# A mixture-of-experts layer: TensorE's expert loop written out, its weight offsets loaded in two groups

### What does this kernel compute?

```python
h = rmsnorm(layernorm(x)) * norm_w
scores = softmax(h @ router_w.T)
topk_w, topk_ids = top_k(scores, 4)             # weights normalised to sum 1
ids = topk_ids.reshape(-1); sort_idx = argsort(ids)
xs = h[sort_idx // 4]                           # 4096 rows, sorted by expert
gu = ragged_dot(xs, w1, group_sizes)            # w1: 32 x 256 x 256
g, u = split(gu, 2, axis=-1)
ys = ragged_dot(silu(g) * u, w2, group_sizes)   # w2: 32 x 128 x 256
routed = sum over the 4 choices of (ys put back in token order) * topk_w
```

### Which lines change?

TensorE's part of the blocks no longer uses `over_blocks`: all 65 steps are written out, with constants where the loop had registers. Its eight offset registers become 34. The first 34 offsets are loaded by three instructions (12, 12 and 10 registers) in front of the blocks, behind `shared_out(3)`; the other 29 by three (12, 12 and 5) at the top of step 34, into registers that are free by then except for those that step 34's own down products still name by `b % 34` (offset 32 and 33 stay where they are). The loads once in four blocks go. `w_off` loses its padding and the memset that cleared it. The other engines keep `over_blocks`.

```diff
-OFF_PAD = 5
+HELD, AT_ONCE = 34, 12
...
-        w_off = small("w_off", [1, OFF_PAD + MAX_BLOCKS + RING], I32)
+        w_off = small("w_off", [1, MAX_BLOCKS], I32)
...
             shared_out(3)
+            offsets = [pe.alloc_register(f"offset{n}") for n in range(HELD)]
+
+            def load_offsets(a, b):
+                for n in range(a, b, AT_ONCE):
+                    some = min(AT_ONCE, b - n)
+                    pe.load(offsets[n - a:n - a + some], w_off[0:1, n:n + some])
+
+            load_offsets(0, HELD)
             pe.wait_ge(shared_ready, 4)
...
-            offsets = [pe.alloc_register(f"offset{n}") for n in range(2 * RING)]
-
-            def group(b):
-                pe.load(offsets, w_off[0:1, bass.ds(b - RING + OFF_PAD, 2 * RING)])
-
-            def offset(back):
-                return pe.snap(offsets[RING + back], min_val=0, max_val=(EXPERTS - 1) * D)
-
-            def step(b, n, r, q):
-                g = (r - (RING - 1)) % RING
-                if g == 0:
-                    group(b)
-                if n < MAX_BLOCKS:
-                    at = offset(g)
+            def offset(b):
+                return pe.snap(offsets[b % HELD], min_val=0, max_val=(EXPERTS - 1) * D)
+
+            def step(b, r, q):
+                if b == HELD:
+                    load_offsets(HELD, MAX_BLOCKS)
+                if b < MAX_BLOCKS:
+                    at = offset(b)
                     pe.wait_ge(xs_ready, b + 1)
...
-                if n >= 2:
-                    at = offset(g - 2)
+                if b >= 2:
+                    at = offset(b - 2)
...
-            group(-1)
-            over_blocks(pe, step)
+            for b in range(MAX_BLOCKS + 2):
+                step(b, b % RING, b // RING)
...
-            note(dve.memset(w_off[:, :], 0))
             link(dve.memset(x_row[:, :], 0))
...
-            dve.tensor_copy(w_off[:, OFF_PAD:OFF_PAD + MAX_BLOCKS], ps[0:1, 7, 0:MAX_BLOCKS]).then_inc(offsets_ready, 1)
+            dve.tensor_copy(w_off[:, :], ps[0:1, 7, 0:MAX_BLOCKS]).then_inc(offsets_ready, 1)
```

More of the change, by code:

```diff
@@ L902, in step @@
+            def step(b, r, q):
[3 more added lines that the diff above has]
+                    at = offset(b)
                     pe.wait_ge(xs_ready, b + 1)
                     for c in range(DC):
-                        last = pe.matmul(ps[:, n % 2, 0:D], xs_feat[:, r, c, :], w1_sb[:, bass.ds(at + c * EXPERTS * D, D)],
+                        last = pe.matmul(ps[:, b % 2, 0:D], xs_feat[:, r, c, :], w1_sb[:, bass.ds(at + c * EXPERTS * D, D)],
@@ L905, in step @@
                                          start=(c == 0), stop=(c == DC - 1))
                     last.then_inc(gate_up, 1)
-                if 1 <= n <= MAX_BLOCKS:
+                if 1 <= b <= MAX_BLOCKS:
                     pe.wait_ge(act_ready, b)
-                    pe.transpose(ps[:, 4 + (n - 1) % 2, 0:P], act_sb[:, (r - 1) % RING, :], ident[:, :]).then_inc(act_turned, 1)
-                if n + 2 < MAX_BLOCKS:
-                    turn_x(b + 2, n + 2, (r + 2) % RING, q + int(r >= RING - 2))
@@ L912, in step @@
-                if n >= 2:
-                    at = offset(g - 2)
+                    pe.transpose(ps[:, 4 + (b - 1) % 2, 0:P], act_sb[:, (r - 1) % RING, :], ident[:, :]).then_inc(act_turned, 1)
+                if b + 2 < MAX_BLOCKS:
+                    turn_x(b + 2, b + 2, (r + 2) % RING, q + int(r >= RING - 2))
+                if b >= 2:
+                    at = offset(b - 2)
                     pe.wait_ge(act_feat_ready, b - 1)
-                    pe.matmul(ps[:, 6 + n % 2, 0:D], act_feat[:, (r - 2) % RING, :], w2_sb[:, bass.ds(at, D)],
+                    pe.matmul(ps[:, 6 + b % 2, 0:D], act_feat[:, (r - 2) % RING, :], w2_sb[:, bass.ds(at, D)],
```

### What does the profiler show before the change?

The page is one execution under the profiler, slowest core; times in us unless marked ns, Lnnn a source line. Parts: engine busy times, 40 slices in busy tenths (PEclk is TensorE's granted clock), DMA queues, the critical chain, the costliest instruction groups (busy, mean ns, idle before and its releaser), DMA issues.

```text
span 391.6 us, 8832 instructions
## 1 busy us (share of the span) xinstructions
PE 330.8 (84%) x3031; PEld 224.8 (57%) x3032; DVE 234.5 (60%) x685; ACT 158.2 (40%) x304; POOL 166.0 (42%) x281
## 2 busy tenths in 40 slices
PE   8689699898988899979979898999999999999300
PEld 7256444445655446545657654588887878878100
DVE  4345578677979867778521316335555555556577
ACT  2353334334554326465557735034343343434000
POOL 5373442335464325324424443315555555555400
PEclk9989959759999959999969999999999999999755
DMA  5373649906171020052002392335545554453393
GB/s 198 107 210 112 173 145 311 288 21 227 45 248 39 29 81 29 29 171 75 29 3 53 113 285 91 96 96 162 151 144 160 146 151 152 147 157 113 97 388 127
DMA packets 41504, 52.85 MB, mean 135 GB/s; under 512 B 4736, under 2 KB 36640, under 8 KB 41472
## 3 DMA queue, kind: packets, MB, share of 16 engines
q1 hardware_dynamic: 32176, 33.77, 29.1%
q0 software_dynamic: 5328, 14.57, 10.9%
q10 hardware_dynamic: 3968, 4.07, 3.3%
HBM read 28.11 MB, written 17.86 MB: 117 GB/s over the span
## 4 chain that ended last, share of the span: by engine, by line
PE 59%; DVE 13%; issue 8%; DMA 7%; POOL 6%; ACT 4%; SPq 1%; ACTq 1%; POOLq 0%; DVEq 0%
PE ps L904 15%; PE ps L760 7%; PE ps L915 7%; PE ps L716 7%; PE ps L741 6%; DVE x_sb L1277 4%; PE ps L882 4%; PE ps L689 3%; DVE row_max L1080 3%; DMA q_stack<-neg_max 3%; POOL xs_dram L627 2%; PE ps L909 2%; PE ps L719 1%; PE ps L788 1%; PE ps L780 1%
## 5 line engine op out<-in xcount | busy, mean ns | idle before, releaser
L1080 DVE TENSOR_REDUCE row_max<-ps 128x1 f32<-128x512 f32 (+3 forms) x152 | 93.2, 656 | 19.2 <-PE ps L719 14.1
L654 POOL DMA_INDIRECT pair_dram<-ys_sb,row_i x63 | 60.4, 959 | 59.5 <-DVE row_i L1238 50.3
L716 PE MATMUL ps<-k_stack,q_stack 96*128 96x512 bf16 (+3 forms) x192 | 59.4, 365 | 10.5 <-DVE row_max L1080 9.7
L904 PE MATMUL ps<-w_sb,xs_feat 128*128 x252 | 66.0, 384 | 2.6 <-ACT xs_feat L1038 2.6
L741 PE MATMUL ps<-q_stack,k_stack 98*128 98x128 bf16 x576 | 53.3, 234 | 4.8 <-DMA q_stack<-neg_max 2.9
L904 PEld LDWEIGHTS ps<-w_sb,xs_feat 128*128 128x128 f32 x252 | 46.6, 190 | 13.5 <-issue 7.7
L741 PEld LDWEIGHTS ps<-q_stack,k_stack 98*128 98x128 bf16 x576 | 39.6, 106 | 18.0 <-issue 11.6
L1032 ACT ACTIVATE silu_sb<-ps 128x128 f32<-128x128 f32 x63 | 17.5, 278 | 64.1 <-PE ps L904 64.1
L627 POOL DMA_INDIRECT xs_dram<-h_tok,slot_i x32 | 32.4, 1013 | 17.8 <-DVE slot_i L1165 8.9
L1247 DVE COPY act_feat<-ps 128x128 f32<-128x128 f32 x63 | 18.4, 292 | 33.4 <-PE ps L909 33.4
L915 PE MATMUL ps<-w_sb,act_feat 128*128 x126 | 37.7, 382 | 0.0
(11 more groups left out here) (147 smaller groups left out, 467.6 us busy)
## 6 DMA issues: line engine op xcount, KB each, us to landing
w_sb<-in_L_ffn_w SPq DMA_DIRECT2D x8, 1024.0 KB, 6.3
xs_tok<-xs_dram SPq DMA_DIRECT2D x63, 128.5 KB, 2.1
xs_dram<-zeros SPq DMA_DIRECT2D x1, 4112.0 KB, 17.3
gathered<-pair_dram SPq DMA_DIRECT2D x8, 512.0 KB, 6.7
w_sb<-in_L_ffn_w SPq DMA_DIRECT2D x1, 2048.0 KB, 9.5
w_sb<-in_L_ffn_w ACTq DMA_DIRECT2D x1, 2048.0 KB, 10.9
q_stack<-parts SPq DMA_DIRECT2D x12, 128.0 KB, 2.5
k_stack<-parts SPq DMA_DIRECT2D x12, 128.0 KB, 2.7
```

The costliest lines, as they stand in the source:

```text
L654: pool.indirect_dma_start(pair_dram, bass.IndirectOffsetOnAxis(row_i[:, b:b + 1], 0), ys_sb[:, b % RING, :], None).then_inc(ys_stored[b % ...
L716: last = pe.matmul(ps[:, a % 2, n * kw:(n + 1) * kw], query(slice(0, ROWS), i, h), k_stack[0:ROWS, h, k0:k0 + kw], start=True, stop=not di ...
L904: last = pe.matmul(ps[:, n % 2, 0:D], xs_feat[:, r, c, :], w1_sb[:, bass.ds(at + c * EXPERTS * D, D)], start=(c == 0), stop=(c == DC - 1))
L1080: dve.tensor_reduce(row_max[:, part, i, heads[0]:heads[-1] + 1], ps[:, a % 2, 0:len(heads) * kw].rearrange("p (h k) -> p h k", h=len(heads ...
```

### How fast was the old version?

| | before |
|---|---|
| median of 3 runs (lowest to highest) | 396.08 us (393.35 to 396.73) |
| the profiled execution: time, span | 393.39 us, 391.6 us |
| mean granted clock of TensorE | 0.912 of full |
| TensorE busy over the span | 330.8 us (84%) |
| TensorE busy from 260 to 360 us, in stretches of 20 us | 19.79, 19.33, 19.34, 19.34, 19.59 us, clock 1.00 |
| VectorE, ScalarE, GpSimd busy from 300 to 320 us | 11.28, 7.59, 11.11 us |
| chain that ended last, by engine | PE 59%, DVE 13%, issue 8%, DMA 7%, POOL 6%, ACT 4% |

### What was expected?

The prediction took TensorE to bound the expert loop, with the turn of its own loop left to gain: 396.08 us less 5.65 for 12 turns plus 0.5 for the late loads gives about 391.0 us, range 388.3 to 394.3.

### Did it help?

Run time went up by 0.79%.

| | before | after |
|---|---|---|
| median (lowest to highest) | 395.84 us (390.01 to 399.63), 20 runs | 399.25 us (393.65 to 402.74), 20 runs |
| ratio after to before, 95% interval | | 1.0079 (1.0041 to 1.0117) |
| profiled execution: time, span | 393.39 us, 391.6 us | 402.74 us, 401.0 us |
| products of block 0 begin | 256.76 us | 262.88 us |
| from there to TensorE's last product | 108.7 us | 111.7 us |

The changed kernel is slower by 0.8%. So the comparison here counts from block 0's products.

The account below looks back on a forecast made before the run.

Parts of the forecast that it names:

- TensorE bounds the blocks: Expert loop: TensorE busy 19.3 to 19.8 of every 20 us from 260 to 360 us, at the full granted clock.
- a gain there reaches the end: Expert loop: all of the gain reaches the kernel's end, because the rest of the chain hangs on the last block.
- the 12 turns: TensorE's own loop over the blocks: 12 turns cost 0.47 us each, 5.65 us, and the change removes all.
- 83.67 - 78.00: Products of blocks 7 and 55 start 83.67 us apart; 48 blocks at 1.625 us would take 78.0.
- the list of waits: Puts 12 turn waits on ScalarE; forecast blamed TensorE's branch, as block 11's copy was done 1.85 us before its weight load.
- the loads in front of the loop: Three loads where TensorE already waits 0.55 us for VectorE and 0.40 us for first rows: nothing or a few tenths.
- the late loads: Three loads at block 34, 29 registers, between busy blocks: 0.5 us allowed, since eight registers at block 7 showed no cost.
- the slower end: Written-out TensorE code not fetched in time: 0.8 us stalls at twelve places, about 400 us; slower by over 1% 0.06.
- the sum: Whole kernel: 396.08 - 5.65 + 0.5, about 391.0 us.

Follow-up runs that it names:

- second trace: The changed kernel run again as it is, against the kernel before: 392.50 us against 391.90, ratio 1.0034 (0.9973 to 1.0096).

### Why was the prediction wrong?

The main cause, outright: three register loads at block 34, of 29 registers in all and each from an address 8 bytes past a multiple of 16, took 3.17, 3.05 and 1.24 us and held TensorE still for 6.4 us; with the lower clock behind that pause the blocks lost 8.9 us, while writing them out had saved 5.9, nearly all of it the turns of the loop. From block 0's products to TensorE's last the blocks went from 108.7 to 111.7 us (110.9 in a second trace), and the kernel from 395.84 to 399.25 where 391.0 was forecast. With the same instructions and only the offsets moved by 8 bytes, so that the loads at block 34 start at multiples of 16, the blocks took 104.4 us (the slow loads, and a pause of 4.3 us, then stood in front of the blocks).

- **That TensorE bounds the blocks, and that a gain there reaches the end: right.** With the blocks written out and the old loads of eight kept, the blocks took 102.8 us and the whole kernel 387.43 us against 391.48 for the kernel before.
- **That the 12 turns cost 0.47 us each, 5.65 in all (83.67 - 78.00 is 5.67), and that ScalarE, which the list of waits named, was not the cause: right.** Written out, with the same loads, the blocks took 5.9 us less, with ScalarE's loop untouched (the other 0.2 us lies outside the turns); every block from 4 to 61 took 1.62 or 1.63 us.
- **That the loads in front of the loop cost little: right.** The three took 0.88 to 1.22 us each, and TensorE waited for VectorE there 0.55 us as before.
- **That the late loads cost 0.5 us: wrong, and it turned the sign.** The term was drawn from one load of eight that showed no cost at block 7. No cost meant hidden, not short. That load has a row of its own on the queue of TensorE's sequencer, 0.6 us, and what hides it is the time by which the sequencer runs ahead of the products: the first late load began at 315.8, 1.36 us before block 34 was due at 317.16 us (315.53 + 1.625). Eight registers in 0.6 us, scaled to 29, would be 2.2 us, so at least 0.8 us of pause (an estimate from those rows). The three loads measured 3.17 + 3.05 + 1.24 = 7.45 us, and the pause 6.4. With 36 offsets held instead of 34, which puts the late loads on multiples of 16 bytes, three loads of 0.85, 1.04 and 0.87 us left a pause of 1.8 us, and the kernel took 388.76 us against 391.48.
- **What the prediction could not have scaled from the old rows: the start address.** All 17 loads of the kernel before start at a multiple of 16 bytes, thanks to five words of padding in front of the offsets, which the change took out; the late loads of the changed kernel start at bytes 136, 184 and 232. With the offsets moved by two words the slow loads moved: 3.45, 2.89 and 2.40 us in front of the blocks, 0.86, 1.05 and 0.59 us at block 34. Three loads of the same kind put into the kernel before, behind its loop, took 3.16, 3.05 and 1.24 us and made TensorE pause 6.3 us there.
- **That the slower end would come from code fetched too late: wrong mechanism.** No instruction packet moved between 316 and 324 us, and the written-out blocks with the old loads had no pause at all. That this rival's 400 us lies near the measured 399.25 is chance.
- **The clock was not in the sum.** After the pause of 6.4 us the granted clock was 0.50 for 2.9 us and 0.67 for the next 2.7, and two blocks took 3.36 and 2.30 us instead of 1.625, 2.4 us more (one block and 1.5 us in the second trace); after a pause of 1.8 us it stayed at 1.00.

The Trainium skill, in "Runtime: NRT & Kernel Launch", section "Instruction fetch mechanics", puts a register load at about 200 ns a register, even in bulk. The page speaks of registers loaded from HBM, and these come from SBUF. The estimate by that figure is 5.8 us for 29 registers, where the traces have 7.45. They come near it only for the loads that start off a multiple of 16 bytes (0.24 to 0.29 us a register), and not for eight registers in 0.59 us or 12 in 0.85.

### What carries over to other kernels?

A load of registers has a duration, even where the rows show no wait for it: look it up on the sequencer's queue, compare it with the time by which that sequencer runs ahead, and spread small loads rather than gather them in one place on the engine that bounds the stage. Start each load at a multiple of 16 bytes, and before removing a pad in front of such a table, work out what addresses it had been giving. To save a loop's turn, write the blocks out and leave the loads alone: that part was worth 1.6% here (0.8 to 2.4), and the rest of the change gave it back.

### What did the runs show of the hardware?

TensorE's loads of registers from SBUF in these traces; the start is counted from a multiple of 64 bytes:

| start byte | registers | us |
|---|---|---|
| multiple of 16 (no jump just before) | 8 | 0.59 to 0.61; the first 0.78 |
| 0, 48, 96 | 12 | 0.88 to 1.04 |
| 144, 192 | 12 | 0.85 to 1.05 |
| 96 | 10 | 1.22 |
| 240 | 5 | 0.59 |
| 240 | 3 | 0.87 |
| 8, 56, 136, 184, 216, 232 | 12 | 2.89 to 3.45 |
| 104 | 10 | 2.40 |
| 232, 264 | 5 | 1.24 |

Those but the first load of eight fit a price of 0.24 to 0.35 us for each read, where a read takes four registers at once if the load starts at a multiple of 16 bytes, and one register if not or where fewer than four are left: five registers from byte 240 are two reads (0.59 us), three are three (0.87 us), 12 from byte 136 are twelve (3.17 us). That is worked out from the durations; starts 4 or 12 bytes past a multiple of 16 were not tried. That a load of 12 with such a start takes three times as long was not expected before the trace showed it.

The loads of eight behind a jump back took 0.80 to 0.85 us instead of 0.59. They also began later. Two rows of the kernel before, the load of block 7 without a jump in front and that of block 11 behind the first one:

```profile
L891 PEldq TENSOR_LOAD <-w_off x1: 599/599/599, 266.2 to 266.2; - x1
...
L891 PEldq TENSOR_LOAD <-w_off x1: 814/814/814, 273.2 to 273.2; - x1
```

The first began 1.2 us before its block's products (267.36), the second 0.7 us before they were due (272.24 + 1.625 = 273.87). So, as an estimate, the jump held the sequencer back 0.5 us and the longer load 0.2 us, and its lead hid a part of that. No run took the jump away and kept the longer load, so the split is not shown; the turn as a whole is what was taken away.
